# Clearing a stage's semaphores by ranges of numbers

### What does this kernel compute?

```python
def _layernorm(x, axis=-1, eps=1e-05):
    m = jnp.mean(x, axis=axis, keepdims=True)
    v = jnp.var(x, axis=axis, keepdims=True)
    return (x - m) / jnp.sqrt(v + eps)
...
    x = L0_attn_x
    mod = (_silu(L0_c) @ L0_wmod).reshape(L0_c.shape[0], 6, 1, -1)
    sa, ca, ga, sb, cb, gb = (mod[:, 0], mod[:, 1], mod[:, 2], mod[:, 3], mod[:, 4], mod[:, 5])
    ga = (2 * (ga >= 0) - 1) * jnp.maximum(jnp.abs(ga), 0.25)
    gb = (2 * (gb >= 0) - 1) * jnp.maximum(jnp.abs(gb), 0.25)
    h = _layernorm(x, axis=-1) * (1 + ca) + sa
    x = x + ga * _L0_attn_ref(h, L0_attn_W_attn, L0_attn_W_proj)
    h = _layernorm(x, axis=-1) * (1 + cb) + sb
    x = x + gb * _L0_ffn_ref(h, L0_ffn_router_weight, L0_ffn_router_bias, L0_ffn_gate_up_proj, L0_ffn_gate_up_bias, L0_ffn_down_proj, L0_ffn_down_bias)
...
```

### What was edited?

One loop over the stage's semaphores, which gave one clear instruction each, becomes a loop over the unbroken runs of their numbers, with one clear instruction for each run.

```diff
--- before.py
+++ after.py
@@ -69,8 +69,14 @@
         with self.nc.Block() as block:
             @block.gpsimd
             def _(pool):
-                for sem in self.sems:
-                    pool.sem_clear(sem)
+                for numbers in runs(sorted(sem.num for sem in self.sems)):
+                    pool.sem_clear(numbers)
+
+
+def runs(numbers):
+
+    ends = [n for n, k in enumerate(numbers) if n + 1 == len(numbers) or numbers[n + 1] != k + 1]
+    return [range(numbers[first], numbers[last] + 1) for first, last in zip([0] + [n + 1 for n in ends], ends)]
 
 
 def tiles(x):
```

### What did one profiled run look like?

How to read it: one execution, slowest core, us unless ns; L and a number is a source line. 1 busy time by engine, 2 the same in 40 slices (tenths; PEclk the granted TensorE clock), 3 DMA queues, 4 the chain that set the end, 5 groups by cost and what they waited for, 6 DMA issues and landing times. The chain is left out here.

```text
span 4104.2 us, 89655 instructions
## 1 busy us (share of the span) xinstructions
PE 3413.5 (83%) x35845; PEld 2394.4 (58%) x35845; DVE 3046.9 (74%) x7163; ACT 2149.4 (52%) x4384; POOL 380.8 (9%) x340
## 2 busy tenths in 40 slices
PE   5899999999899989999984556899779987677776
PEld 3555555555688857777762344566556665444444
DVE  4777777777599956666657867788568886688867
ACT  2566666666677735454443333677337772244431
POOL 1000000000000000000000001333123320100000
PEclk8999999999999979999996778999989999788889
DMA  3000000000100010000000000000000000000000
GB/s 105 3 4 4 4 3 4 4 4 4 38 1 1 1 37 2 1 2 1 2 2 15 1 24 5 12 1 2 14 6 2 1 2 4 17 3 3 3 2 21
DMA packets 30889, 37.25 MB, mean 9 GB/s; under 512 B 14457, under 2 KB 24721, under 8 KB 29201
## 3 DMA queue, kind: packets, MB, share of 16 engines
q1 hardware_dynamic: 30480, 31.55, 2.5%
HBM read 27.39 MB, written 2.18 MB: 7 GB/s over the span
## 5 line engine op out<-in xcount | busy, mean ns | idle before, releaser
L1025 DVE TENSOR_REDUCE a_row_max<-a_to_dve_bank 128x4 f32<-128x1024 f32 (+1 forms) x512 | 625.4, 1221 | 145.5 <-PE a_to_dve_bank L814 130.7
L916 ACT ACTIVATE res_arena<-a_to_act_bank 128x1024 f32<-128x1024 f32 x384 | 384.7, 1024 | 228.5 <-PE a_to_act_bank L814 112.0
L832 PE MATMUL a_to_dve_bank<-a_kT,a_qT 64*128 64x256 bf16 (+1 forms) x2560 | 213.5, 264 | 66.9 <-DVE a_row_max L1025 61.7
L3163 ACT ACTIVATE w_probs<-w_scores_bank,w_shift,w_inverse 128x128 f32<-128x128 f32 x512 | 191.4, 481 | 131.8 <-DVE w_shift L3274 131.8
L870 PE MATMUL a_outs<-res_arena,a_v 128*32 128x128 f32 x6144 | 247.5, 287 | 1.2 <-ACT a_featured L925 0.9
L1665 ACT ACTIVATE a_probs<-a_scores_bank,a_shift 128x256 f32<-128x256 f32 (+1 forms) x512 | 211.8, 458 | 69.3 <-DVE a_shift L1722 69.3
L1675 ACT COPY a_probsT<-a_turned_bank 128x512 f32<-128x512 f32 x192 | 117.3, 611 | 245.3 <-PE a_turned_bank L1589 245.2
L3191 POOL TENSOR_TENSOR w_inverse<-w_total,w_power 128x16 f32<-128x16 f32 x64 | 184.5, 2901 | 442.4 <-DVE w_total L3237 442.3
L851 PE MATMUL a_to_act_bank<-a_qT,a_kT 64*128 64x128 bf16 (+1 forms) x1792 | 202.4, 303 | 4.5 <-DMA a_qT<-a_maxT 3.7
L870 PEld LDWEIGHTS a_outs<-res_arena,a_v 128*32 128x32 f32 x6144 | 153.5, 112 | 80.9 <-issue 54.6
L907 ACT COPY a_qT<-a_to_act_bank 128x2048 bf16<-128x2048 bf16 (+1 forms) x96 | 151.7, 1581 | 70.1 <-PE a_to_act_bank L762 70.0
(11 more groups left out here) (399 smaller groups left out, 8636.8 us busy)
## 6 DMA issues: line engine op xcount, KB each, us to landing
res_gate<-gates SPq DMA_DIRECT2D x8, 1024.0 KB, 7.3
a_qT<-a_maxT SPq DMA_DIRECT2D x192, 8.0 KB
a_qT<-a_maxT SPq DMA_DIRECT2D x192, 2.0 KB
res_arena<-in_L_gate_up SPq DMA_DIRECT2D x1, 2048.0 KB
res_arena<-mod_rows SPq DMA_DIRECT2D x1, 2048.0 KB, 9.5
out<-res_x SPq DMA_DIRECT2D x1, 2048.0 KB, 8.7
cst_wmod<-in_L_wmod SPq DMA_DIRECT2D x4, 384.0 KB, 4.5
res_arena<-in_L_w SPq DMA_DIRECT2D x1, 1536.0 KB, 6.9
```

The source lines that it names most:

```text
L832: mm = pe.matmul(bank[:, c:c + w], self.qT[slot][r, row + u, qt * P:(qt + 1) * P], self.kT[slot][r, (row + u) // a.sets, 0:w], start=(u == ...
L916: to_act.emptied(self.nc.scalar.activation(self.probs[exps % 4][:, :, :].rearrange("p a q -> p (a q)"), bank[:, :], ACT.Exp, scale=self.a. ...
L1025: to_dve.emptied(dve.tensor_reduce(self.row_max[:, qt, :, row:row + units], bank[:, :].rearrange("p (a u k) -> p a u k", a=2, u=units), AX ...
L3163: ins = self.nc.scalar.activation(self.probs[t][:, c, g, :], scored[:, at_bank:at_bank + P], ACT.Exp, bias=self.shift[:, t, c, g:g + 1], s ...
```

### How fast was the old version?

| what | before |
|---|---|
| time, median of 3 runs | 4095.95 us (4093.57 to 4104.13) |
| the profiled execution's own time | 4106.04 us |
| its span in the profile | 4104.2 us |
| granted TensorE clock, mean | 0.925 |
| PE busy | 3413.5 us (83%) |
| DVE busy | 3046.9 us (74%) |
| ACT busy | 2149.4 us (52%) |
| POOL busy | 380.8 us (9%), 340 instructions |

### What did the forecast say?

The prediction took GpSimd's sequencer alone to bound the kernel where the change acts; some 260 clears at 71 to 83 ns give 18 to 22 us, nothing added, so 20 us off: 4076 us, 8 times in 10 between 4068 and 4089.

### What happened to the run time?

Change in run time: -0.42%.

The time fell from 4099.39 us (median of 6 runs, 4093.57 to 4104.13) to 4081.57 us (median of 6 runs, 4079.10 to 4086.39): 17.8 us between the medians, ratio 0.9958 with a 95% interval of 0.9945 to 0.9971, that is 12 to 23 us.

The account below looks back on a forecast made before the run.

Parts of the forecast that it names:

- everything stands still while GpSimd clears: Behind each stage all engines wait until the last semaphore is cleared; VectorE idle 3.37 us at the first boundary shown.
- 13 to 26 clears would stay: At the stage boundaries, a stage's numbers form one or two unbroken runs, so some 13 to 26 of 283 clears stay.
- a clear takes 71 to 83 ns from start to start: At the boundaries, single clears start every 83 ns (first shown) or 71 ns (last compute stage), though shown as 44 ns.
- 18 to 22 us: Forecast gain at the boundaries: some 260 clears removed at 71 to 83 ns each, all on the path.
- a wide clear takes the 44 ns of a single one: At the boundaries, one clear of a wide range was expected to take the same 44 ns as a single clear.
- The rival of half the gain: Range clears work number by number, 44 ns each, 12.5 us for 283; about 9 us saved, 4087 us; within 0.3%: 0.19.
- The rival of a slower end: TensorE's clock around 3700 us falls to 0.76; 350 us grow by up to 55, about 4131 us; slower by over 0.3%: 0.04.
- The predicted 4076 us: Whole kernel's forecast time after subtracting 20 us of clears, 0.5% less; faster by over 0.3% given 0.77.

### Why was the prediction right?

The main cause: 283 clears, one every 71 ns, stood between the barriers of the stage boundaries while no engine had other work, and 19 clears of ranges stand there now. That shortens VectorE's idle time at eleven boundaries (behind the constants and between the computing stages) from 30.0 to 13.2 us and the wait ahead of the store from 2.03 to 0.96 us: 17.9 us, and the measured medians lie 17.8 us apart (4099.39 to 4081.57 us; the interval is 12 to 23 us). With all clears kept as single ones but 270 of them moved into the next stage the kernel took 4083.84 us against 4102.46 beside it; with each clear given twice, 4124.70 us. So neither the number of instructions nor the barriers make the gain, but the time that the clears hold the path.

- That everything stands still while GpSimd clears: right. Behind the first attention VectorE's idle time grew and shrank with the clears: 3.37 us with 31 of them, 5.57 with 62, 1.05 with one clear of the range.
- That 13 to 26 clears would stay, one or two a stage: right in number, 19. That the numbers of a stage lie unbroken was assumed; one stage's lie in three pieces.
- That a clear takes 71 to 83 ns from start to start: 71 is right. The 83 came of dividing 2.5 us by 30 steps; in the start times of that trace 29 of the steps are 70 or 71 ns and one is 421 ns. The one pause of 350 ns was spread over all clears, and gave the upper end of the 18 to 22 us that were forecast as the gain. The 264 clears that went, at 71 ns, and the two pauses of the whole trace (0.65 us) are 19.4 us.
- That a wide clear takes the 44 ns of a single one: wrong in size. They take up to 216 ns, and the 19 together 2.2 us, where 19 times 44 ns would be 0.8 us. Less this 1.3 us, the 19.4 us are 18.1 us, where 20 us were forecast and 17.8 measured. Both slips went the same way; the larger is that a duration was read off clears of one number and used for clears of thirty.
- The rival of half the gain (44 ns for each number within the range, 12.5 us in all): fell. The measured 2.2 us for 283 numbers are 8 ns a number. Its gain of about 9 us also leans on the 83 ns; with 283 clears at 71 ns it is 7.6 us.
- The rival of a slower end (TensorE's granted clock falls from 0.88 to 0.76 in layer 3's attention): did not come. Over that whole stage the clock was 0.83 before and 0.84 after, and it took 434.87 and 435.26 us.
- The predicted 4076 us rested on the first three runs of before, with a median of 4095.95 us; 4099.39 us over six moves the starting point by 3.4 us. Together with the 2 us of the gain this is the distance to 4081.57 us.

### What carries over to other kernels?

Work between two barriers, where no other engine has any, costs its full time, however small its engine's share of the span: GpSimd was busy for 9% of it, its semaphore instructions are not even counted in that, and they cost 0.4%. Read such a cost from start to start and from the idle time of another engine, not from the shown duration (44 ns shown, 71 ns paid), and look for a single pause before you divide a span by its steps. There are two ways to be rid of it, fewer instructions or the same ones given where other engines work. Behind the first attention the second left VectorE idle for 0.91 us, where the first left 1.05; over eleven boundaries they left 12.1 and 13.2 us. So doing both should bring some 0.1 us a boundary over the change alone; that is an estimate from these two sums, and it was not run.

### What did the runs show of the hardware that was not expected?

- The time of a range clear grows with its width, but not from the first number on. With ranges cut to at most four numbers most clears took 47 ns, some 52. Of the whole ranges, their widths taken from the counts of single clears at the same boundaries, 1 number took 44 ns, 9 numbers 92, 17 numbers 131, 22 numbers 156, 24 numbers 158, 28 numbers 180, 31 numbers 200, 33 numbers 216. From 9 to 33 that is about 5 ns a number; what makes a piece of four 47 in one place and 52 in another was not tried.
- Rows of single clears have pauses of some 290 to 350 ns at places that change with the program: one in the first attention's clears and one in the FP4 stage's clears before, four over the whole program when the clears were doubled. What ends them the traces do not show, and it was not tried.
- A boundary with its clears taken out costs about 0.85 us of VectorE's time, 0.47 us ahead of the clear and 0.38 us behind it (behind the first attention, after the change). Over the eleven boundaries the 13.2 us of waits, less 2.1 us of clears, are 1.0 us each. So an estimated 10 to 12 us for twelve boundaries are left by this change.
